# Finding each src among the sorted dst by a search on three engines, in place of a table of places gathered through the DMA

## The edit

No counts, no `node_tab` and no gathers from it. The sorted `dst` lies in SBUF with 392 values to a partition, and each `src` value is looked up there. For each column of 128 sources TensorE transposes a broadcast of the values, VectorE compares it with the first dst of each partition (`floor`), giving a step of zeros and ones, and TensorE multiplies this step with the differences between a partition's dst values and those of the partition ahead (`t_hi`, `t_lo`, float16), which yields in PSUM, for each source, the 392 dst values of the one partition where it would stand, and, in two further columns, that partition's number. Counting how many of the 392 are below, and at or below, the source takes two passes with a sum: on VectorE for the even columns and on ScalarE (Sign) for the odd. Some 17 small operations on VectorE per chunk turn the counts into `nidx` and `fidx`. The search runs beside the gathers of x[dst]. The copy of x into node rows moves from there to push 0, two blocks for each chunk, and the clearing of the first table of sums moves from ScalarE's queue to SyncE's. An edge whose source has no place reads one of 128 rows of zeros by partition, not one of 112 by node.

```diff
 # GpSimd
-            pool.wait_ge(nt_out, 16)
-            for c in range(2):
-                start_places(0, c)
-                for k in range(CC):
-                    place_column(c, k)
-            pool.wait_ge(adds_clear[0], 16 * CLEARS)
-            def add_and_place(i, c):
-                start_places(i, c + 2)
-                start_add(0, i, c)
-                for k in range(CC):
-                    place_column(c % 2, k)
-                    add_column(0, i, c, k)
...
-            for r in (1, 2):
-                if r == 1:
-                    pool.wait_ge(adds_clear[1], 16 * CLEARS)
+            for r in range(PUSHES):
+                if r < 2:
+                    pool.wait_ge(adds_clear[r], 16 * CLEARS)
 # ScalarE
+            with act.Fori(0, PAIRS) as i:
+                for c in range(2):
+                    for k in range(1, CC, 2):
+                        act.wait_ge(row_ready, i * (2 * CC) + (c * CC + k + 1))
+                        act.wait_ge(row_act, i * CC + (c * (CC // 2) + k // 2 + 1))
+                        row, spare = m2[:, (k % 4) * 512:(k % 4) * 512 + COLS], spare_a[k // 2 % 2]
+                        nc.scalar.activation(spare[0], row, ACT.Sign, bias=above_of[c][:, k:k + 1], scale=1.0, accum_out=le[c][:, k:k + 1])
+                        nc.scalar.activation(spare[1], row, ACT.Sign, bias=below_of[c][:, k:k + 1], scale=1.0,
+                                             accum_out=lt[c][:, k:k + 1]).then_inc(row_act, 1)
...
                         if r == 0:
+                            load_block(i, 2 * s)
+                            load_block(i, 2 * s + 1)
                             root(ln_base[0], i, 2, s)
...
                         nc.scalar.activation(arow[s], m2[:, 0:W], ACT.Copy).then_inc(arow_ready, 1)
+                        if r == 0:
+                            node_block(i, 2 * s)
+                            node_block(i, 2 * s + 1)
 # TensorE
-            def count(k, at, start, stop):
-                pe.wait_ge(*at)
-                for h in range(2):
-                    ins = nc.tensor.matmul(m1[h][:, 0:HALF], hot_hi[k % 2],
-                                           hot_lo[k % 2][:, h * HALF:(h + 1) * HALF], start=start, stop=stop)
-                return ins
+            def search(i, c):
+                def dups(q):
+                    batch = TILES4 * c + q
+                    pe.wait_ge(step_ready, i * (2 * TILES4) + (batch + 1))
+                    for u in range(4):
+                        ins = nc.tensor.transpose(tp[(c + q) % 2][:, u * P:(u + 1) * P],
+                                                  srcl[c][:, 4 * q + u:4 * q + u + 1].to_broadcast([P, P]), ident[:, :])
+                    ins.then_inc(ldup_ready, 1)
+
+                pe.wait_ge(look_in, i * 2 + (c + 1))
+                dups(0)
+                dups(1)
+                for q in range(TILES4):
+                    pe.wait_ge(step_ready, i * (2 * TILES4) + (TILES4 * c + q + 3))
+                    for u in range(4):
+                        k = 4 * q + u
+                        pe.wait_ge(row_act if u % 2 else row_dve, i * CC + (c * (CC // 2) + k // 2 + 1))
+                        for n, t in enumerate((t_hi, t_lo)):
+                            of_e = above[(c + q) % 2][:, u * P:(u + 1) * P]
+                            nc.tensor.matmul(m2[:, u * 512:u * 512 + COLS], of_e, t[:, 0:COLS], start=n == 0, stop=n == 1)
+                            ins = nc.tensor.matmul(m1[c][:, 2 * k:2 * k + 2], of_e, t[:, COLS:COLS + 2], start=n == 0, stop=n == 1)
+                        ins.then_inc(row_ready, 1)
+                    if q + 2 < TILES4:
+                        dups(q + 2)
 # VectorE
-            def histogram(i, c):
...
-            def places(i, c, more):
...
+            def search(i, c, more, taken=None):
+                s, cols = c % 2, of(i, c)
+                def at_or_below(q):
+                    dve.wait_ge(ldup_ready, i * (2 * TILES4) + (TILES4 * c + q + 1))
+                    V.tensor_scalar(above[(c + q) % 2], tp[(c + q) % 2][:, :], floor[:, :], None, ALU.is_ge).then_inc(step_ready, 1)
+                at_or_below(0)
+                for q in range(TILES4):
+                    if q + 1 < TILES4:
+                        at_or_below(q + 1)
+                    for u in range(0, 4, 2):
+                        k = 4 * q + u
+                        row, v = m2[:, u * 512:u * 512 + COLS], src_of[s][:, k:k + 1]
+                        dve.wait_ge(row_ready, i * (2 * CC) + (c * CC + k + 1))
+                        dve.wait_ge(row_dve, i * CC + (c * (CC // 2) + k // 2 + 1))
+                        spare = spare_d[k // 2 % 2]
+                        V.tensor_scalar(spare[0], row, v, None, ALU.is_le, ALU.add, accum_out=le[s][:, k:k + 1])
+                        V.tensor_scalar(spare[1], row, v, None, ALU.is_lt, ALU.add, accum_out=lt[s][:, k:k + 1]).then_inc(row_dve, 1)
+                    if q == 2 and taken is not None:
+                        take_dst(i, *taken)
+                    if q == 4 and more:
+                        stage_src(i, c + 1)
...
-                    places(i, c, more)
+                    rows_of(i, c)
```

More of the change, by code:

```diff
@@ L25 @@
 NBLK = NPP // CC
-ZROWS = 112
+ZROWS = 128
 CARRY_ROWS = EP
@@ L45 @@
 TILES4 = CC // 4
-HALF = NPP // 2
+SCALE = 1.0 / 32
+HI = 2048.0
 class Steps:
@@ L85, in gnn_kernel @@
         node_rows = by_row[2][NODE_ROWS:NODE_ROWS + NN, :].rearrange("(p n) f -> p (n f)", p=P)
-        node_tab = nc.dram_tensor("node_tab", [NN, 2], FP32)
         sums = {r: nc.dram_tensor(f"sums{r}", [TROWS, F], FP32) for r in range(R0, ROUNDS)}
@@ L107, in gnn_kernel, with part @@
         o = CC * P + 3 * W + 8 * P
[L108 to L112, removed]
+        def part(n):
+            nonlocal o
+            o += n
+            return xs[:, o - n:o]
+        df, diff = part(COLS + 2), part(COLS + 2)
+        quot = part(COLS + 2).bitcast(I32)
+        t_hi, t_lo = (part((COLS + 2) // 2).bitcast(FP16) for _ in range(2))
+        above = [part(2 * P).bitcast(FP16) for _ in range(2)]
+        spare_d, spare_a = ([[part(COLS // 2).bitcast(BF16) for _ in range(2)] for _ in range(2)] for _ in range(2))
+        srcl, src_of, above_of, below_of, le, lt = ([part(CC) for _ in range(2)] for _ in range(6))
         src_i, dst_i = sb("src_i", [P, COLS], I32), sb("dst_i", [P, COLS], I32)
@@ L146, in gnn_kernel @@
         aht, h1t = [hid[:, k * 512:(k + 1) * 512] for k in range(2)], [hid[:, k * 512:(k + 1) * 512] for k in (2, 3)]
[L147 to L150, removed]
         state, dstate, st2 = sb("state", [P, F]), sb("dstate", [P, F]), sb("st2", [P, AROW])
@@ L161, in gnn_kernel @@
         last_t = sq[0:F, 0:P]
-        quot = xc[:, 0:COLS].bitcast(I32)
         s1, s2, mean = sb("s1", [P, CC]), sb("s2", [P, CC]), sb("mean", [P, CC])
@@ L168, in gnn_kernel @@
         lneps = sb("lneps", [P, 1])
-        ident = sb("ident", [P, P])
+        identx = sb("identx", [P, P + 1])
+        ident, shift = identx[:, 1:P + 1], identx[:, 0:P]
         zrow = zeros[:, 0:F]
         neg = sb("neg", [1, 2], I32)
-        ocol, dcol = sb("ocol", [P, 1]), sb("dcol", [P, 1])
+        ocol, dcol, zcol, floor = (sb(n, [P, 1]) for n in ("ocol", "dcol", "zcol", "floor"))
         tp, m1 = [ps(f"tp{k}", [P, 512]) for k in range(2)], [ps(f"m1{k}", [P, 512]) for k in range(2)]
@@ L195, in gnn_kernel @@
         aidx_staged, added = sem("aidx_staged"), sem("added")
[L196 to L200, removed]
+        df_ready, shifted = sem("df_ready"), sem("shifted")
+        look_in, ldup_ready, step_ready, row_ready, row_dve, row_act = (
+            sem("look_in"), sem("ldup_ready"), sem("step_ready"), sem("row_ready"), sem("row_dve"), sem("row_act"))
         state_in = sem("state_in")
@@ L255, in _ @@
             sp.dma_start(by_row[2][DUMP:DUMP + P, :], zeros[:, 0:AROW]).then_inc(dump_clear, 16)
+            av = by_row[0].rearrange("(p n) f -> p (n f)", p=P)
+            for k in range(CLEARS):
+                sp.dma_start(av[:, k * ZW:(k + 1) * ZW], zeros).then_inc(adds_clear[0], 16)
+                sp.wait_ge(adds_clear[0], 16 * (k + 1))
             with sp.Fori(0, PAIRS) as i:
@@ L263, in _ @@
                 sp.nop(nofuse=True)
-            sp.wait_ge(npos_ready, 1)
-            sp.dma_start(node_tab[:, :].rearrange("(p n) f -> p (n f)", p=P), npos).then_inc(nt_out, 16)
             av = by_row[1].rearrange("(p n) f -> p (n f)", p=P)
@@ L373, in _ @@
             pool.iota(epos[:, :], [[1, COLS]], base=0, channel_multiplier=COLS, allow_small_or_imprecise_dtypes=True).then_inc(iotas, 1)
-            st.done(pool.memset(ident[:, :], 0.0))
+            st.done(pool.memset(identx[:, :], 0.0))
             pool.affine_select(out=ident[:, :], in_=ident[:, :], compare_op=ALU.not_equal, fill=1.0, base=0,
@@ L379, in _ @@
             pool.iota(dcol[:, :], [[0, 1]], base=DUMP, channel_multiplier=1, allow_small_or_imprecise_dtypes=True).then_inc(iotas, 1)
```

(163 more changed lines are left out.)

31 lines of the change are left out of this document (removed).

## The computation

```python
h = relu(layernorm(x)); x = x + L0(h, edge_weight, src, dst, 3)      # three weighted sums
h = relu(layernorm(x)); x = x + L1(h, edge_index, W1_l, b1, W1_r, W2_l, b2, W2_r)
h = relu(layernorm(x)); x = x + L2(h, edge_attr_32, eps, src, dst)
h = relu(layernorm(x)); x = x + L3(h, edge_index, edge_weight)

def L0(emb, edge_weight, row, col, num_layers):    # row = src, col = dst
    X = emb
    for _ in range(num_layers):
        X = segment_sum(edge_weight[:, None] * X[col], row, num_segments=n)
    return X
# L1, L2, L3 gather rows by src and take segment sums over dst
```

## Where the time went without the edit

| what | value |
|---|---|
| median time (3 runs) | 6320.8 us (6312.03 to 6321.07) |
| profiled execution, its own time | 6322.68 us |
| its span in the trace | 6321.0 us |
| busy: GpSimd (POOL) | 4677.3 us, 74% |
| busy: VectorE (DVE) | 2608.3 us, 41% |
| busy: TensorE (PE) | 1674.4 us, 26% |
| busy: ScalarE (ACT) | 542.9 us, 9% |
| indirect adds (L483), 1176 | 1571 ns each on GpSimd, 3.1 us from issue to landing |
| gathers of x[dst] (L445), 392 | 1000 ns each on GpSimd, 132.0 us idle between all of them |
| gathers from node_tab | first at 546.3 us, last at 1702.1 us |
| indirect adds | first at 621.2 us, last at 3476.1 us |
| copy of x into node rows: stores | 28 of 896.0 KB, 5.6 us from issue to landing |
| granted TensorE clock over the span | 0.567 of full speed |

### Its profile

One profiled execution on the slowest core, in us unless ns is written; L12 is line 12 of the kernel. 1 busy time (PEld: TensorE's weight loads), 2 busy tenths in 40 slices (PEclk: granted clock), 3 DMA queues, 4 the chain that ended last, 5 costly groups with the idle time before them and its releaser, 6 DMA issues.

```text
span 6321.0 us, 36018 instructions
## 1 busy us (share of the span) xinstructions
PE 1674.4 (26%) x7131; PEld 1252.4 (20%) x7131; DVE 2608.3 (41%) x4376; ACT 542.9 (9%) x820; POOL 4677.3 (74%) x3956
## 2 busy tenths in 40 slices
PE   4344221122124233143230133233323322331000
PEld 0002221112123223133220122222212212221000
DVE  6455233223122212022210577655546667776331
ACT  1000000000000000000000122111111212220000
POOL 7777888888867777677777777677667767774777
PEclk8776555555555555555555555566655655555555
DMA  8311222121122222232222222211112112222110
GB/s 320 119 42 36 19 19 19 12 19 12 6 36 26 21 25 14 24 31 26 26 14 8 62 70 70 59 47 47 46 42 54 47 39 56 58 58 66 44 44 18
DMA packets 306058, 284.96 MB, mean 45 GB/s; under 512 B 226682, under 2 KB 258720, under 8 KB 302800
## 3 DMA queue, kind: packets, MB, share of 16 engines
q0 software_dynamic: 257824, 63.70, 13.9%
q1 hardware_dynamic: 38240, 162.72, 7.1%
q10 hardware_dynamic: 9920, 57.84, 2.5%
HBM read 155.79 MB, written 135.96 MB: 46 GB/s over the span
## 4 chain that ended last, share of the span: by engine, by line
POOL 53%; issue 26%; DMA 16%; DVE 2%; POOLq 1%; PE 1%; ACT 0%; SPq 0%; DVEq 0%; ACTq 0%
POOL g L445 31%; DMA adds<-xs,aidxst 15%; POOL adds L483 15%; POOL out_dram L570 5%; POOL hid L467 2%; POOLq L483 0%; PE m L796 0%; DMA st<-adds,idx 0%; PE tp L790 0%; DMA sums<-carry,cidx 0%; DVE late L888 0%; POOLq L479 0%; PE m L732 0%; PE m L741 0%; DVE xc L1024 0%
## 5 line engine op out<-in xcount | busy, mean ns | idle before, releaser
L483 POOL DMA_INDIRECT adds<-xs,aidxst x1176 | 1847.7, 1571 | 561.7 <-issue 393.0
L445 POOL DMA_INDIRECT g<-sums,idxst x1176 | 1219.3, 1037 | 381.6 <-issue 381.6
L790 PE MATMUL tp<-ident,srcst 128*128 128x128 f32 x1176 | 272.4, 398 | 1630.2 <-DVE srcst L882 1561.4
L796 PE MATMUL m<-xs 128*128 128x32 f32 x2352 | 510.6, 401 | 400.7 <-DVEq L1137 223.4
L796 PEld LDWEIGHTS m<-xs 128*128 128x128 f32 x2352 | 504.9, 332 | 413.0 <-DVEq L1137 230.2
L790 PEld LDWEIGHTS tp<-ident,srcst 128*128 128x128 f32 x1176 | 197.0, 202 | 1698.8 <-issue 1566.8
L570 POOL DMA_INDIRECT out_dram<-g,idxst x392 | 396.9, 1012 | 150.9 <-issue 123.8
L445 POOL DMA_INDIRECT g<-adds,idxst x392 | 409.5, 1045 | 124.7 <-issue 124.7
L467 POOL DMA_INDIRECT hid<-node_tab,hid x392 | 395.1, 1008 | 128.8 <-issue 119.2
L445 POOL DMA_INDIRECT g<-in_x_dram,idxst x392 | 392.0, 1000 | 132.0 <-issue 132.0
L726 PE MATMUL tp<-ident,ah 128*128 128x128 f32 x784 | 175.7, 378 | 1124.2 <-DVE ah L1042 1124.2
(11 more groups left out here) (186 smaller groups left out, 2990.4 us busy)
## 6 DMA issues: line engine op xcount, KB each, us to landing
adds<-dl ACTq DMA_DIRECT2D x28, 896.0 KB, 5.6
g<-adds SPq DMA_DIRECT2D x28, 896.0 KB, 4.4
dl<-adds SPq DMA_DIRECT2D x28, 896.0 KB, 4.4
sums<-late SPq DMA_DIRECT2D x56, 448.0 KB, 2.5
adds<-xs,aidxst POOLq DMA_INDIRECT x1176, 3.1
g<-sums,idxst POOLq DMA_INDIRECT x1176
e<-sums SPq DMA_DIRECT2D x42, 448.0 KB, 3.6
adds<-late ACTq DMA_DIRECT2D x12, 1048.0 KB, 4.1
```

The costliest lines, as they stand in the source:

```text
L445: pool.indirect_dma_start(g[s][:, k * width:(k + 1) * width], None, tab, bass.IndirectOffsetOnAxis(idxst[s][:, k:k + 1], 0)).then_inc(g_fu ...
L483: pool.indirect_dma_start(adds[r][:, :], bass.IndirectOffsetOnAxis(aidxst[s][:, k:k + 1], 0), arow[s][:, k * F:(k + 1) * F], None, bounds_ ...
L790: ins = nc.tensor.transpose(dup[(s + q) % 2][:, u * P:(u + 1) * P], srcst[:, 4 * q + u:4 * q + u + 1].to_broadcast([P, P]), ident[:, :])
L796: ins = nc.tensor.matmul(m2[:, k * F:(k + 1) * F], sel[:, k * P:(k + 1) * P], amsg[:, k * F:(k + 1) * F], start=True, stop=True)
```

## Measured

Faster: a run takes 6.2% less time than it did.

The changed kernel takes 5926.0 us (median of 4 runs, 5919.9 to 5934.5) against 6320.1 us: a ratio of 0.938, 95% interval 0.9366 to 0.9394, so 394 us less. The profiled span fell from 6321.0 to 5918.2 us, by 402.8 us.

A forecast was written before the change was run, and what follows sets the result against it. GpSimd's indirect DMAs, one after another, were taken to bound the kernel. From 6321 us, less 308 (push 0) and 47 (wait), plus 25 (search) and 25 (copy), came 6016; predicted 6015 us, range 5950 to 6090.

The forecast's parts named there:

- Removal of the gathers: In push 0: without the 392 gathers from the table it should run like push 1, 1168 - 860 = 308 us saved.
- The wait ahead of push 0: Between the gathers of x[dst] and push 0: of 92 us some 45 stay for merging the first chunk, 47 saved.
- The copy of x beside the adds: In push 0: 28 stores of 896 KB run beside adds that wait for their landing; slower landings cost 25 us.
- The search: Beside the gathers of x[dst]: 38 us a chunk against 37.3, ending the stage 10 to 40 us later, taken as 25.
- TensorE's work: In the search: likely limit, about 1.15 us a source column, 32 us a chunk, from products of at most 378 ns.
- The 6 us: At each chunk's end in the search: VectorE's small operations hold TensorE back by an estimated 6 us.
- The 28 us for all of VectorE's work: In the search: VectorE's work of a chunk takes about 28 us, about 16 of it the two counting passes.
- The other side: In the search: engines' handover not overlapped, 2.2 us a column, 860 us, total about 6340; slower by over 0.2% given 0.04.

## Looking back

### Why the prediction was right in direction, and wrong in the size of the saving and in the cost of the search

**The main cause.** The kernel gains 394 us because GpSimd no longer issues the 392 indirect gathers from the table of places, of which 336 stood in one line with the adds of push 0, the first of three rounds of indirect adds. With such gathers alone put back into the changed kernel it took 6315.6 us, 0.9989 of the time before. With these gathers alone left out of the kernel before (its places made up), it took 5881.5 us, 440 us less. The new search neither gave nor cost anything that shows in these times: with the search, and with the copy of x put back where it was, the kernel took 5879.5 us, 2 us less than those 5881.5 without it. The changed kernel lies 46.5 us above those 5879.5 because it moved the copy. In the profile GpSimd's busy time in push 0 fell by 337.7 us and push 0 by 338.9 us. The Trainium skill's "DMA: Bandwidth & Descriptors", section "Latency and other measured facts", puts the first byte of a DMA issued from GpSimd at about 1 us, for the work of emitting it. The nearest number here is GpSimd's busy time for such a gather, 1008 ns for 8 bytes for each of 128 rows, which agrees in size; when the first byte moved no run here shows.

**Removal of the gathers (predicted: push 0 shorter by 308 us, the wait ahead of it by 47): right in kind, and this larger term is one of the two steps that failed.** The 308 us came from subtracting the length of push 1 from that of push 0, with the bound between them at 1790 us, while push 0 ended at 1817.5 us. That cut 28 us off push 0 and added them to push 1. From the first and last start of their own instructions the stretches are 1196.3 and 831.3 us, a difference of 365 us. Moreover push 1 holds 35 us at its start in which GpSimd has nothing to add (from 1817.5 to 1852.6 us), because the carried rows are read and the first chunk is merged first. Push 0 without the gathers and without the copy of x took 808.1 us, 12 us more than the rest of push 1, so the removal itself is worth 388 us there (1196.3 - 808.1) and not 308. The wait ahead of push 0 shrank by 37.9 us, 9 less than predicted: the merge of the first chunk, with the small operations before it, took 46.8 us.

**The copy of x beside the adds (predicted: 25 us lost): right in kind, but half the size.** With the copy moved back beside the gathers of x[dst], the changed kernel took 5879.5 us in place of 5926.0, and push 0 808.1 us in place of 857.4: the copy costs 49 us there. In push 0 GpSimd waits for adds to land (88.7 us with the copy, 28.5 without), and in the gathers of x[dst] it does not, so the same traffic is dear in one and nearly free in the other (521.2 us for the last gather with the copy, 519.1 without). The Trainium skill's "DMA: Bandwidth & Descriptors", section "SWDGE vs HWDGE vs iDMA", says that each DMA engine goes round-robin over its queues, those fed by GpSimd and by the other engines alike. That some adds land later beside the copy agrees with this (the longest landing was 7.8 us in place of 5.8, 41 waits in place of 14, at a median of 3.1 us in both); no run here shows the order inside a DMA engine.

**The search (predicted: TensorE needs 32 us a chunk and 6 more while VectorE holds it back, 38 in all against 37.3 for the gathers, so it overruns them and costs 25 us): wrong. This is the other step that failed.** With three quarters of the gathers of x[dst] left out, the search ran at its own pace, 29.4 us a chunk against 36.0 for the gathers. In the changed kernel it was hidden entirely; GpSimd waited for it once, for 0.3 us. The term that was off is TensorE's work: it was busy for 18.5 us a chunk and not 32. The estimate added up mean durations of products (378 ns), but products overlap: by busy time the same 788 products took 278 ns each (219.4 / 788), and a whole source column took 0.66 us (240.4 us for 364 columns), not 1.15. (The estimate's own terms, two products, two tiny ones at 0.1 us and a transpose of 0.23, even add up to 1.19, and an overrun of 0.7 us in each of 14 chunks is 10 us, not 25.) The 6 us were right: TensorE waited 6.3 us a chunk for VectorE behind the chunk's small operations, and another 4.3 us for counting passes. The 28 us for all of VectorE's work were near, too: it was busy 25.8 us a chunk, 88% of the time, and so it and not TensorE is the limit of the search.

**The stage of the search got shorter, not longer: not foreseen.** The last gather of x[dst] is issued 16.5 us earlier, 12 us of it because each gather holds GpSimd for 969 ns in place of 1000. Together with the overrun that did not come this is 41 us of the 98 us between the predicted and the measured saving (305 and 403 us in the profile); push 0 has 56 us (80 from the removal, less 24 from the copy), the rest of the kernel 10, and the wait ahead of push 0 gives 9 back.

**The other side (three engines that do not overlap, a search of 860 us):** nothing of it came to pass. A source column took 1.05 us at the search's own pace (29.4 / 28), not 2.2, so the three engines' work did overlap.

### What to carry to other kernels

Where one engine issues all indirect DMAs and each gather costs it a microsecond (here 1008 ns for 8 bytes a row, 1000 ns for 128), a lookup of 8 bytes a row is dear. A brute-force comparison on three engines that wait for it anyway is free, so long as its pace stays under that of the issue it hides behind (here 29.4 against 36.0 us a chunk). Move bulk traffic beside DMAs whose landing does not gate the next issue, not beside ones where it does (here 2 us against 49). In an estimate take an engine's busy time for each piece of work, not the mean duration of overlapping instructions, and take the bounds of a stage from the first and last start of its own instructions.

### What the runs showed of the hardware that was not expected

The gathers of x[dst] got faster when the histogram went, though neither touches the other's data. GpSimd's gathers between 260 and 520 us, by line and form, in four kernels: the kernel before, the kernel before without table gathers, the changed kernel, and the changed kernel with the copy beside the gathers (the only one of them that copies in this stretch).

```profile
L445 POOL DMA_INDIRECT g<-in_x_dram,idxst x198 | 196.9, 995 | 63.8 <-issue 63.8
```

```profile
L445 POOL DMA_INDIRECT g<-in_x_dram,idxst x199 | 197.6, 993 | 63.9 <-issue 63.9
```

```profile
L446 POOL DMA_INDIRECT g<-in_x_dram,idxst x202 | 195.9, 970 | 64.8 <-issue 64.8
```

```profile
L446 POOL DMA_INDIRECT g<-in_x_dram,idxst x202 | 195.4, 967 | 66.1 <-issue 66.1
```

With the histogram a gather took 993 to 995 ns, with the search 967 to 970, and the copy made no difference, although it raised the traffic in this stretch from 41 to 108 GB/s. Over the whole stage it was 1000 against 969 ns, 12 us for 392 gathers. What differs beside them is VectorE's work: the histogram compares float16 values from SBUF and writes bfloat16, 784 elements a partition in 433 ns, while the search reads PSUM and sums, 392 elements in 621 ns.

The Trainium skill's "SBUF — State Buffer", section "Who interferes with whom", says that a `tensor_scalar` can take the SBUF ports which VectorE shares with GpSimd, but not the form that also writes out its accumulator, and that GpSimd can't write its descriptors meanwhile. By that rule the histogram would hold gathers up and the search's counting passes would not, which is what the means show. The single gathers agree: between 100 and 500 us, 118 of 302 took 0.97 us or more in the kernel before, and 14 of 310 in the changed kernel. The histogram's wide comparison ran beside 111 of those 118, and beside only 60 of the 184 shorter ones; the narrow comparison that goes with it ran beside 111 and 56. No run isolated the port, so this cause is argued and not shown.
